# A graph-convolution kernel with 17 block slots, half-block digit stages, and x kept in SBUF

**Profile.** How to read it: one execution, slowest core, us unless ns; L and a number is a source line. 1 busy time by engine, 2 the same in 40 slices (tenths; PEclk the granted TensorE clock), 3 DMA queues, 4 the chain that set the end, 5 groups by cost and what they waited for, 6 DMA issues and landing times.

```text
span 1006.9 us, 14719 instructions
## 1 busy us (share of the span) xinstructions
PE 887.7 (88%) x5964; PEld 812.1 (81%) x5964; DVE 566.6 (56%) x399; ACT 584.7 (58%) x915; POOL 183.2 (18%) x173
## 2 busy tenths in 40 slices
PE   1087789789899899899989999899989999999997
PEld 0087779789889889898988898789868888888885
DVE  4111331431412462444526768989978888888885
ACT  2865135035154356666877756564388777778774
POOL 4000000000000032351225543653210000000000
PEclk9999899899999998999999999899999999999999
DMA  9999899999999999999999999699979999999960
GB/s 350 405 397 405 345 388 403 373 412 406 410 386 417 419 405 404 420 420 419 389 416 410 410 407 406 259 344 363 374 304 404 393 394 391 370 390 399 374 272 31
DMA packets 55362, 379.62 MB, mean 377 GB/s; under 512 B 6384, under 2 KB 6512, under 8 KB 10624
## 3 DMA queue, kind: packets, MB, share of 16 engines
q1 hardware_dynamic: 52704, 370.24, 91.8%
q0 software_dynamic: 2592, 8.46, 2.2%
HBM read 374.47 MB, written 4.19 MB: 376 GB/s over the span
## 4 chain that ended last, share of the span: by engine, by line
PE 59%; DMA 25%; DVE 4%; issue 4%; ACT 4%; POOL 3%; SPq 1%; ACTq 0%; DVEq 0%; POOLq 0%
PE main_ps L875 26%; DMA block_sb<-rows_adj 13%; PE main_ps L902 10%; PE main_ps L908 10%; PE main_ps L904 10%; DMA block_sb<-adj 6%; DMA guest_sb<-adj 5%; DVE low_sb L794 2%; DVE acc_sb L731 1%; ACT high_sb L1008 1%; POOL dinv_sb L1087 1%; PE turn_ps L917 1%; PE z_ps L854 1%; ACT z_sb L989 1%; ACT block_sb L978 1%
## 5 line engine op out<-in xcount | busy, mean ns | idle before, releaser
L875 PE MATMUL main_ps<-z_sb,block_sb 128*128 128x129 f32 x3040 | 361.7, 280 | 16.0 <-DMA block_sb<-adj 12.1
L875 PEld LDWEIGHTS main_ps<-z_sb,block_sb 128*128 128x128 f32 x3040 | 355.8, 197 | 19.7 <-DMA block_sb<-adj 14.3
L978 ACT ACTIVATE block_sb<-block_sb 128x2048 f32<-128x2048 f32 (+3 forms) x102 | 141.2, 1386 | 199.1 <-DMA block_sb<-rows_adj 199.0
L794 DVE TENSOR_TENSOR low_sb<-block_sb,high_sb 128x2048 fp32r<-128x2048 f32 x94 | 218.6, 2335 | 41.1 <-ACT high_sb L1008 40.9
L902 PE MATMUL main_ps<-high_sb,zhi_sb 128*128 128x512 f32 x528 | 210.6, 399 | 2.2 <-ACT high_sb L1008 1.7
L904 PE MATMUL main_ps<-high_sb,zlo_sb 128*128 128x512 f32 x528 | 207.1, 392 | 0.0
L1008 ACT ACTIVATE high_sb<-block_sb 128x2048 fp32r<-128x2048 f32 x94 | 179.3, 1916 | 43.5 <-PE main_ps L908 32.9
L765 DVE TENSOR_TENSOR total_sb<-total_sb,main_ps 128x516 f32<-128x516 f32 (+1 forms) x80 | 55.0, 689 | 211.3 <-PE main_ps L875 211.2
L908 PE MATMUL main_ps<-low_sb,zhi_sb 128*128 128x512 f32 x528 | 142.9, 392 | 0.6 <-DVE low_sb L794 0.6
L875 PE MATMUL main_ps<-z_sb,guest_sb 128*128 128x129 f32 x928 | 118.7, 290 | 19.0 <-DMA guest_sb<-adj 19.0
L875 PEld LDWEIGHTS main_ps<-z_sb,guest_sb 128*128 128x128 f32 x928 | 115.5, 206 | 21.2 <-DMA guest_sb<-adj 20.9
(11 more groups left out here) (57 smaller groups left out, 575.1 us busy)
## 6 DMA issues: line engine op xcount, KB each, us to landing
block_sb<-adj SPq DMA_DIRECT2D x189, 1024.0 KB, 8.0
block_sb<-rows_adj SPq DMA_DIRECT2D x71, 1024.0 KB, 9.3
guest_sb<-adj SPq DMA_DIRECT2D x67, 1024.0 KB, 7.6
guest_sb<-rows_adj SPq DMA_DIRECT2D x22, 1024.0 KB, 8.8
x_sb<-x SPq DMA_DIRECT2D x16, 256.0 KB, 9.0
xres_sb<-x POOLq DMA_DIRECT2D x16, 256.0 KB, 6.7
out<-y_sb POOLq DMA_DIRECT2D x16, 256.0 KB, 6.9
wT_sb<-wT SPq DMA_DIRECT2D x1, 64.0 KB, 2.3
```

What stands on the lines that cost most here:

```text
L794: nc.vector.tensor_tensor(low_sb[slot_of[n]][:], slot_ap(slot_of[n]), high_sb[k % STAGES][:], ALU.subtract).then_inc(low_ready, 1)
L875: mm = nc.tensor.matmul(stat_tile(pair, c), tile[:, a, c * P:(c + 1) * P], z_sb[:, j, a], start=first and a == 0 and c % 2 == 0, stop=a == ...
L978: nc.scalar.activation(piece, piece, ACT.Copy, accum_out=pieces_sb[:, s, a, which:which + 1]).then_inc(pieces_done, 1)
```

**Starting point.**

| what | value |
|---|---|
| median of 3 runs | 1008.38 us (1007.57 to 1011.41) |
| profiled execution | 1008.71 us, span 1006.9 us |
| TensorE busy | 887.7 us, 88% |
| VectorE busy | 566.6 us, 56% |
| ScalarE busy | 584.7 us, 58% |
| DMA | 379.62 MB, 377 GB/s over the span |
| loads of 1 MB | 256 of adj, 93 of rows_adj |

**Task.**

```python
def _L0_gnn_ref(X, A, W, b):
    n = A.shape[0]
    A_hat = A + jnp.eye(n, dtype=A.dtype)
    d_inv_sqrt = A_hat.sum(axis=1) ** (-0.5)
    A_norm = d_inv_sqrt[:, None] * A_hat * d_inv_sqrt[None, :]
    H = A_norm @ X
    return H @ W.T + b
h = jnp.maximum(_layernorm(x, axis=-1), 0.0)
x = x + _L0_gnn_ref(h, adj, L0_gnn_W, L0_gnn_b)
```

**Patch.** SLOTS goes from 16 to 17, the space coming from smaller buffers: the row-sum accumulator holds half a block, one carry buffer takes the place of hT_sb and of the two of taken_sb, and xres_sb goes. The high parts are staged in four half blocks instead of three whole ones, and rounding, subtraction and products of the high part go by halves. The row sum of a block is two additions of half a block (one for a strip's first block), and the fold is one addition. x stays in x_sb after the normalisation; GpSimd adds the bias and multiplies by the root of the row sum, VectorE adds that to the strip's total, and the output is scaled once at the end; so the second load of x goes, and the load of x for strip i waits until strip i - 2 has been dealt with so. The lists BANDS, AHEAD and LOWER_DIGITS, MIX and LONG_FROM have other values. The sum of BANDS, the kept blocks off the diagonal, goes from 27 to 32, that of LOWER_DIGITS from 24 to 25. The planner's costs follow.

```diff
-STAGES = 3
+HALVES = 4
+STAGES = HALVES // 2
 BANKS = 4
 SETS = 2
 
 
 
-BANDS = [6, 3, 4, 2, 2, 3, 3, 1, 2, 0, 0, 1, 0, 0, 0, 0]
-
-AHEAD = [0, 19, 41, 30, 19, 0, 1, 1, 0, 0, 0, 0, 0, 0, 0, 0]
-
-LOWER_DIGITS = [0, 0, 0, 0, 0, 0, 0, 0, 0, 0, 1, 2, 2, 7, 4, 8]
+BANDS = [5, 5, 2, 3, 3, 3, 3, 2, 2, 1, 2, 0, 1, 0, 0, 0]
+
+AHEAD = [0, 26, 35, 36, 11, 0, 2, 1, 0, 0, 1, 0, 0, 0, 0, 0]
+
+LOWER_DIGITS = [0, 0, 0, 0, 0, 0, 0, 1, 2, 0, 0, 3, 3, 6, 2, 8]
...
-LONG_FROM = 8
-KEPT_FIRST, AHEAD_FIRST, MIX = False, False, 0.9
+LONG_FROM = 11
+KEPT_FIRST, AHEAD_FIRST, MIX = False, False, 0.8
...
-STAGE_END = 7
+STAGE_END = 6
 DIGIT_ENDS = [15, 13, 11, 9, 7, 5]
-SLOTS = 16
+DIGIT_PAIRS = [15, 13, 11, 9, 7, 5]
+SLOTS = 17
...
-        high_sb = [nc.alloc_sbuf_tensor_at(f"high{k}_sb", [P, TILES, STRIP], F32R,
-                                           offset=block_at + (STAGE_AT + k) * slot_bytes) for k in range(STAGES)]
+        high_sb = [nc.alloc_sbuf_tensor_at(f"high{k}_sb", [P, 2, STRIP], F32R,
+                                           offset=block_at + STAGE_AT * slot_bytes + k * (slot_bytes // 2))
+                   for k in range(HALVES)]
...
-                        sp.wait_ge(h_turned, i - 1)
+                        sp.wait_ge(rest_done, rest_place[i - 2])
...
-                mine = sum_order[s]
-                if n == mine[0]:
-                    return
-                if n == mine[1]:
-                    held = slot_ap(slot_of[mine[0]]).rearrange("p a i -> p (a i)")
+                halves = tile.rearrange("p (h a) i -> p h (a i)", h=2)
+                if n == sum_order[s][0]:
                     if s > 0:
                         dve.wait_ge(folded, s)
+                    nc.vector.tensor_tensor(acc_sb[:], halves[:, 0], halves[:, 1], ALU.add).then_inc(sums_done, 1)
                 else:
-                    held = acc_sb[:]
-                    dve.wait_ge(sums_done, sum_place[n] - 1)
-                nc.vector.tensor_tensor(acc_sb[:], held, tile.rearrange("p a i -> p (a i)"),
-                                        ALU.add).then_inc(sums_done, 1)
+                    for h in range(2):
+                        dve.wait_ge(sums_done, sum_place[n] - 2 + h)
+                        nc.vector.tensor_tensor(acc_sb[:], acc_sb[:], halves[:, h], ALU.add).then_inc(sums_done, 1)
 
             def fold(s):
-                mine = sum_order[s]
-                if len(mine) > 1:
-                    summed = acc_sb[:]
-                    dve.wait_ge(sums_done, sum_place[mine[-1]])
-                else:
-                    summed = slot_ap(slot_of[mine[0]]).rearrange("p a i -> p (a i)")
-                    if s > 0:
-                        dve.wait_ge(folded, s)
-                nc.vector.tensor_tensor(acc_sb[:, 0:2 * STRIP], summed[:, 0:2 * STRIP], summed[:, 2 * STRIP:4 * STRIP],
-                                        ALU.add).then_inc(halves_done, 1)
-                dve.wait_ge(halves_done, s + 1)
+                dve.wait_ge(sums_done, sum_place[sum_order[s][-1]])
...
-                dve.wait_ge(high_ready, k + 1)
-                nc.vector.tensor_tensor(low_sb[slot_of[n]][:], slot_ap(slot_of[n]), high_sb[k % STAGES][:],
-                                        ALU.subtract).then_inc(low_ready, 1)
+                for h in range(2):
+                    dve.wait_ge(high_ready, 2 * k + h + 1)
+                    nc.vector.tensor_tensor(low_sb[slot_of[n]][:, 2 * h:2 * h + 2], slot_ap(slot_of[n])[:, 2 * h:2 * h + 2],
+                                            high_sb[(2 * k + h) % HALVES][:], ALU.subtract).then_inc(low_ready, 1)
...
-            def output(e):
-                dve.wait_ge(outputs_scaled, e + 1)
-                dve.wait_ge(rest_done, rest_place[strip_of_output[e]])
-                nc.vector.tensor_tensor(y_sb[:, e % 2], y_sb[:, e % 2], total_sb[:, strip_of_output[e], :, 0:D],
-                                        ALU.add).then_inc(outputs_done, 1)
+            def add_rest(s):
+                dve.wait_ge(x_unscaled, s + 1)
+                wait_total(dve, s, "rest", s)
+                held = total_sb[:, s, :, 0:D]
+                nc.vector.tensor_tensor(held, held, x_sb[:, s % 2], ALU.add).then_inc(rest_done, 1)
+
+            def sum_output(e):
+                dve.wait_ge(products_turned, turn_place[finals[e]])
+                wait_total(dve, strip_of_output[e])
+                if e == 0:
+                    dve.wait_ge(folded, NS)
+                if e >= 2:
+                    dve.wait_ge(stored[e % 2], 16 * (e // 2))
+                nc.vector.tensor_tensor(y_sb[:, e % 2], total_sb[:, strip_of_output[e], :, 0:D], turn_ps[:],
+                                        ALU.add).then_inc(outputs_summed, 1)
...
-                pe.wait_ge(high_ready, k + 1)
+                for h in range(2):
+                    high = high_sb[(2 * k + h) % HALVES]
+                    pe.wait_ge(high_ready, 2 * k + h + 1)
+                    for a in range(2):
+                        nc.tensor.matmul(bank, zhi_sb[j][:, 2 * h + a], high[:, a],
+                                         start=first and h + a == 0, stop=False, skip_group_check=True)
+                        mm = nc.tensor.matmul(bank, zlo_sb[j][:, 2 * h + a], high[:, a],
+                                              start=False, stop=False, skip_group_check=True)
+                    mm.then_inc(highs_used, 1)
                 for a in range(TILES):
-                    nc.tensor.matmul(bank, zhi_sb[j][:, a], high[:, a],
-                                     start=first and a == 0, stop=False, skip_group_check=True)
-                    nc.tensor.matmul(bank, zlo_sb[j][:, a], high[:, a],
-                                     start=False, stop=False, skip_group_check=True)
-                pe.wait_ge(low_ready, k + 1)
-                for a in range(TILES):
+                    if a % 2 == 0:
+                        pe.wait_ge(low_ready, 2 * k + a // 2 + 1)
...
-                if k >= STAGES:
-                    act.wait_ge(splits_done, k - STAGES + 1)
-                nc.scalar.activation(high_sb[k % STAGES][:], slot_ap(slot_of[n]), ACT.Copy).then_inc(high_ready, 1)
+                for h in range(2):
+                    if 2 * k + h >= HALVES:
+                        act.wait_ge(highs_used, 2 * k + h - HALVES + 1)
+                        act.wait_ge(low_ready, 2 * k + h - HALVES + 1)
+                    nc.scalar.activation(high_sb[(2 * k + h) % HALVES][:], slot_ap(slot_of[n])[:, 2 * h:2 * h + 2],
...
-                act.wait_ge(products_turned, turn_place[finals[e]])
+                act.wait_ge(outputs_summed, e + 1)
                 act.wait_ge(dinv_ready, NS)
-                if e == 0:
-                    act.wait_ge(folded, NS)
-                    act.wait_ge(rows_summed, NS)
-                if e >= 2:
-                    act.wait_ge(stored[e % 2], 16 * (e // 2))
                 for c in range(TILES):
-                    ins = nc.scalar.activation(y_sb[:, e % 2, c], turn_ps[:, c], ACT.Copy,
+                    ins = nc.scalar.activation(y_sb[:, e % 2, c], y_sb[:, e % 2, c], ACT.Copy,
...
+            def add_bias(s):
+                pool.wait_ge(h_ready, (s + 1) * TILES)
+                if s == 0:
                     pool.wait_ge(bias_loaded, 16)
-                nc.gpsimd.tensor_tensor(xres_sb[:], xres_sb[:], bias_sb[:, None, :].to_broadcast([P, TILES, D]),
-                                        ALU.add).then_inc(xres_biased, 1)
-
-            def add_residual(i):
-                r = rest_place[i]
-                pool.wait_ge(total_scaled, scale_place[i])
-                pool.wait_ge(xres_biased, bias_place[i])
-                held = total_sb[:, i, :, 0:D]
-                nc.gpsimd.tensor_tensor(held, held, xres_sb[:], ALU.add).then_inc(rest_done, 1)
-                if r < NS:
-                    pool.wait_ge(rest_done, r)
-                    load_residual(r)
-
-            rest_order = [n for kind, n in order["POOL"] if kind == "rest3"]
-            dinv_place, scale_place, bias_place = places("POOL", "dinv"), places("POOL", "rest1"), places("POOL", "rest2")
-            assert rest_order == [n for kind, n in order["POOL"] if kind == "rest2"]
+                nc.gpsimd.tensor_tensor(x_sb[:, s % 2], x_sb[:, s % 2], bias_sb[:, None, :].to_broadcast([P, TILES, D]),
+                                        ALU.add).then_inc(x_biased, 1)
+
+            def row_roots(s):
+                pool.wait_ge(dinv_ready, s + 1)
+                nc.gpsimd.tensor_tensor(root_sb[:, s], row_total(s), dinv_sb[:, s], ALU.mult).then_inc(root_ready, 1)
+
+            def unscale(s):
+                pool.wait_ge(root_ready, s + 1)
+                pool.wait_ge(x_biased, s + 1)
+                nc.gpsimd.tensor_tensor(x_sb[:, s % 2], x_sb[:, s % 2],
+                                        root_sb[:, s, :, None].to_broadcast([P, TILES, D]),
+                                        ALU.mult).then_inc(x_unscaled, 1)
...
```

(100 more changed lines are left out.)

51 lines of the change are left out of this document (18 added, 33 removed).

**Forecast.** The prediction took loads to bound the kernel until about 640 us and TensorE after; 13.6 us for five products plus 5 for residual loads minus 4 for jitter and x loads gave about 14 us, so 994 us, range 983 to 1008.

**After the run.** Change in run time: -3.3%.

The changed kernel takes 975.72 us (median of 4 runs, 971.46 to 977.52) against 1007.98 us before, in the same session; the ratio is 0.9669, 95% interval 0.9628 to 0.9709.

A forecast was written before the change was run, and what follows sets the result against it.

The forecast's parts named there:

- loads set the pace until about 640 us: First stage: DMA share 0.96 to 1.00 with TensorE partly idle; from about 640 us on TensorE sets the pace.
- Five products out of the end: Last stage: BANDS sum 27 to 32 moves five blocks' products to their first load, 5 x 2.72 = 13.6 us gained.
- The room that the forecast counted on: Before 640 us: idle TensorE time takes the five moved products, 29 us in the two early windows alone.
- Residual loads: Sixteen 256 KB loads go, 10 us of transfer, half estimated to fall where loads bind: 5 us gained.
- Jitter: Allowance of 4 us lost to jitter and to x loads waiting for a later event on the block loads' queue.
- the way to the other side: VectorE, slowed by halves, becomes the limit; 0.15 us more per 132 digit blocks, a 6 us loss, about 1014 us; slower 0.12.

**Why the prediction was wrong.**

**The main cause.** What made the kernel 32 us faster is mainly a number in the planner, which fixes the order of the work and the slot (the buffer for one block of 1 MB) of every load ahead of time. The change raised the time that it allows between the release of a slot and the start of the next load into it from 2.0 to 3.5 us. With 2.0 the planner gives loads slots that are released too late for them; the loads are issued in one order, so each late one holds back those behind it, and the queue runs thin. Put alone into the kernel before, 3.5 took it from 1006.73 to 986.65 us; put back to 2.0 in the changed kernel, the time was 1007.45 us, that of the kernel before (ratio 1.0009, 0.9979 to 1.0038). Between 50 and 345 us two or fewer loads were in flight for 48.5 us in the kernel before, for 4.9 us with the number alone, for 8.6 us in the changed kernel and for 51.1 us in it with the number put back, and the loads came at 396, 418, 416 and 399 GB/s. With the number alone 116 loads of 1 MB landed in this stretch instead of 110; six at 2.5 us each are 15 us, and the last load that strip 4 (of the sixteen strips of adj) needs landed 15.3 us earlier, at 318.4 us.

**The step that failed.** The prediction rightly said that loads set the pace until about 640 us, and it took their pace as given: the only gain that it looked for there was 5 us, for the bytes of the residual loads (the second load of x) that fall away. It read DMA shares of 0.96 to 1.00 as a queue that is full. The rate beside the share told otherwise: 384 GB/s from 50 to 150 us and 409 from 450 to 550 us in the same kernel, for loads of the same size. At one block of 1.05 MB that is 2.73 against 2.56 us. The planner's costs were passed over, since they do no work on the chip; but here they decide where every load lands and when it may start. What the runs showed in place of the fixed pace: z (the projection by which blocks are multiplied) of the last strip was ready 21.4 us earlier in the changed kernel, and 17.1 us earlier with the planner's number alone.

**A page that bears on it.** A 1 MB load into a nearly empty queue landed 4.8 us after its issue in the kernel before, while the full queue delivered one every 2.5 us (1.05 MB at 418 GB/s); one load at a time would thus, by an estimate from the two, run at about half the rate. The Trainium skill, "DMA: Bandwidth & Descriptors", section "Anatomy of one DMA — SWDGE (gpsimd) path", gives a fixed 2.0 us beside the bytes at 436 GB/s, which by an estimate from it is 4.4 us for such a load. The trace comes near it with 4.8 us (the shortest landing in any run's trace is 4.6 us), though these loads go by SyncE's queue and not by the path that the page measured.

**Five products out of the end: 13.6 us forecast.** The forecast took five products in two digits out of the end, at 2.72 us each. The price held, the count did not. From z of the last strip to the end it is 259.8 us instead of 275.6, 15.8 us less, at an unchanged 2.72 us for a digit block. Four matmuls of the low part belong to one such product; behind that instant TensorE runs 376 of them in the kernel before, 360 in the changed one, and 388 in the changed one with the lists of the kernel before:

```profile
L908 PE MATMUL main_ps<-low_sb,zhi_sb 128*128 128x512 f32 x376 | 101.4, 391 | 0.6 <-DVE low_sb L794 0.6
...
L925 PE MATMUL main_ps<-low_sb,zhi_sb 128*128 128x512 f32 x360 | 97.1, 391 | 0.1
...
L925 PE MATMUL main_ps<-low_sb,zhi_sb 128*128 128x512 f32 x388 | 104.9, 391 | 0.4 <-DVE low_sb L795 0.4
```

That is 94, 90 and 97 products: four left the end and not five, 4 x 2.72 = 10.9 us. Another 4.4 us came in the kernel before with the planner's number alone, with 94 products still there (271.2 us). So that the end shrank by about what was forecast is in part luck. With the old lists the stretch took 280.4 us, and the kernel 992.0 instead of 975.7 us. The room that the forecast counted on was there: with the new lists seven products more are done before z of the last strip than with the old ones, and it came at the same time, 709.9 and 709.5 us. The digit products are 131 in the changed kernel, one fewer than the forecast counted.

**Residual loads: 5 us forecast.** With fifteen of these sixteen loads left out the kernel before took 1000.2 instead of 1008.2 us, 8 us (by the interval 5 to 10), all of it between z of strip 4 and z of the last strip. The estimate that half of their 10 us falls where loads bind was rather low, and lies at the edge of the interval.

**Jitter, and the way to the other side: 4 us, or VectorE as the new limit.** VectorE did not become the limit. A digit block takes it 2.49 us instead of 2.34, below TensorE's 2.72, and from 850 to 950 us TensorE is busy throughout in both kernels with 450 and 452 instructions. What the 4 us for jitter and for the later loads of x came to is not shown, since no run puts these parts back by themselves. The loads of x, which now wait for a later event, hold the load queue for 35.6 us in all in the changed kernel's waits, 30.3 of them between 500 and 700 us; from 550 to 650 us the DMA share falls to 0.87, while TensorE is busy for all of the 100 us. From z of strip 4 to z of the last strip the changed kernel takes 383.6 us, against 381.7 before: what the residual loads had cost is not gained there, with four products more (166 instead of 162) done by the end of it.

**A rival that fell.** The waits of TensorE for scaled z (40.2 us before, 17 of them behind the start; 0.4 after) looked like the missing gain. With the transposes of h back in their old place the changed kernel took 972.1 us: no loss, and 0.9 us of such waits between 55 and 400 us. The place of the transposes is the cause neither of the gain nor of the shorter waits behind the start.

**What stays open.** The effects don't add up: the number is worth 20 us in the kernel before and 32 in the changed one; the old lists cost the changed kernel 16 us, one slot less 17. The change without the number is worth nothing, and with it 986.65 minus 975.7, about 11 us more than the number alone. Why the rest gains nothing without the number was not settled. Nor does the number act in the first strips alone: put back in the changed kernel it cost 12.2 us up to z of strip 4, 12.6 from there to z of the last strip and 5.0 behind it, where two more digit products then stood. That it acts through the slots is argued from the loads in flight; it also moves some steps in the engines' orders (18 of 327 of TensorE's in the kernel before), and no run changes the slots alone.

Of the 23.3 us by which z of strip 4 came earlier, 18.1 came with the number alone. The traces split the other 5.2. The last load that strip 4 needs lands at 315.8 us instead of 318.4; the new lists put one load fewer ahead of it. From that landing to z it takes 10.5 us instead of 13.1. It is 10.5 to 12.2 us in all five runs with the changed code, whatever the number, the lists and the slots, and 13.1 to 15.9 us in the three with the old, so this part goes with the changed code. Which piece of it (row sums by halves, one fold instead of two, the planner's other costs) was not undone by itself.

**What to carry to other kernels.**

Where loads are issued in one order into slots chosen ahead of time, count the loads in flight and read the rate, not the DMA share alone: between 50 and 345 us the kernel before ran at a share of 0.98 and 396 GB/s, and with the same loads in the same order, mostly in other slots, at 418. A cost in a planner that fixes orders and buffers is part of the kernel's work, so a diff of such costs has to be priced by what the choices then wait for. When a gain shows up, date it by a milestone of the program (here z of each strip) before naming its cause: with each undone by itself, that date moved by 1.4 us for the slot, 1.2 for the lists and 0.3 for the residual loads, of 23 us. And count the work that stands behind the milestone: a stretch that shrank by the forecast amount held another number of products than forecast.

**What was not expected of the hardware.**

TensorE's busy time fell with the same instructions. With the planner's number alone it ran the same 5964 matmuls of the trace in 877.7 instead of 887.7 us, at a mean granted clock of 0.982 instead of 0.975. The stretch from 100 to 125 us shows it: before, with the hole in the loads, TensorE stood idle for 3.9 us until a load let it go on at 111.4 us, and from 110.7 to 117.5 us the lower of its two clock levels (1.2 and 2.4 GHz) was granted; over the 25 us it was busy for 18.53 us at a mean granted clock of 0.85. With the number alone it was busy for 19.18 us at 0.93, and ran 152 instructions instead of 133.

Over the whole execution TensorE was busy at the lower level for 45.3 us before and for 27.0 us with the number alone. There the matmuls of a 32-bit product followed one another every 214 ns, at the upper level every 112 ns (medians of both traces); from these numbers an estimate is that 8.7 of the 10.0 us came back through the clock. A wait for loads can thus cost TensorE more than its own length; that the waits caused the lower clock is suggested by their order in the trace, and no run shows it by itself.
